# Six tiles per superstep off GpSimd's gathers instead of five, two of them copied a superstep ahead

**Trace summary.** One profiled execution on the slowest core, in us unless ns is written; L12 is line 12 of the kernel. 1 busy time (PEld: TensorE's weight loads), 2 busy tenths in 40 slices (PEclk: granted clock), 3 DMA queues, 4 the chain that ended last, 5 costly groups with the idle time before them and its releaser, 6 DMA issues.

```text
span 1889.6 us, 49626 instructions
## 1 busy us (share of the span) xinstructions
PE 1263.9 (67%) x7975; PEld 1163.5 (62%) x7975; DVE 1190.4 (63%) x7020; ACT 1183.9 (63%) x8668; POOL 1407.9 (75%) x1508
## 2 busy tenths in 40 slices
PE   2386786768567576676685666666866867667566
PEld 1375575657557566566575666655756757666566
DVE  6974156566676566666666766766667666666663
ACT  4743337567576676685675766765857667667562
POOL 7777777777777777777777777777777777777773
PEclk9997798779788788787897887877878788788788
DMA  9734643443444444434434444434344444443441
GB/s 336 252 107 146 203 123 110 124 124 108 124 117 117 124 116 117 125 109 124 124 109 125 116 116 124 117 117 124 108 124 116 117 124 116 117 125 108 124 123 55
DMA packets 114705, 242.46 MB, mean 128 GB/s; under 512 B 30295, under 2 KB 64866, under 8 KB 114448
## 3 DMA queue, kind: packets, MB, share of 16 engines
q0 software_dynamic: 71312, 194.78, 35.8%
q1 hardware_dynamic: 41876, 39.06, 6.6%
q10 hardware_dynamic: 1260, 6.40, 0.8%
HBM read 227.31 MB, written 12.81 MB: 127 GB/s over the span
## 4 chain that ended last, share of the span: by engine, by line
ACT 26%; POOL 23%; issue 18%; PE 11%; DVE 10%; ACTq 4%; SPq 3%; DMA 3%; DVEq 1%; POOLq 0%
POOL gath L591 23%; ACT early L946 19%; PE p_sum L710 9%; ACTq L938 3%; DVE typ_comp L1141 2%; ACT L831 2%; SPq L510 2%; DVE early L1281 2%; ACT acc L915 1%; PE p_out L660 1%; DMA early<-h_table 1%; DMA gath<-h_table,src_now 1%; ACT L827 1%; DVEq L1268 1%; DVE M L1165 1%
## 5 line engine op out<-in xcount | busy, mean ns | idle before, releaser
L591 POOL DMA_INDIRECT gath<-h_table,src_now x1420 | 1342.3, 945 | 432.7 <-issue 427.2
L710 PE MATMUL p_sum<-M,gath 128*128 128x128 f32 x6400 | 928.4, 314 | 458.7 <-DMA gath<-h_table,src_now 129.8
L710 PEld LDWEIGHTS p_sum<-M,gath 128*128 128x128 f32 x6400 | 901.1, 228 | 492.5 <-issue 397.6
L946 ACT COPY early<-hT 128x2 f32 x8064 | 786.7, 190 | 217.1 <-issue 216.5
L1281 DVE TENSOR_TENSOR early<-hT,p_wide 128x2 f32<-128x2 f32 x5376 | 408.4, 153 | 49.5 <-issue 46.8
L1260 DVE TENSOR_TENSOR acc<-acc,p_sum 128x256 f32 x269 | 113.1, 421 | 461.9 <-PE p_sum L710 262.2
L1165 DVE TENSOR_TENSOR M<-here,p_wide 128x768 f32<-128x768 f32 x269 | 256.5, 954 | 9.2
L915 ACT COPY acc<-acc 128x2048 f32<-128x2048 f32 x24 | 45.6, 1901 | 255.3 <-DVE acc L1260 255.3
L660 PE MATMUL p_out<-basis_sb,acc 128*128 128x256 f32 (+1 forms) x784 | 183.9, 389 | 5.5 <-DVE acc L1260 5.2
L660 PEld LDWEIGHTS p_out<-basis_sb,acc 128*128 128x128 f32 (+1 forms) x784 | 152.5, 195 | 30.4 <-issue 7.4
L1155 DVE TENSOR_TENSOR here<-dloc,p_wide 128x192 f32<-128x192 f32 x269 | 94.3, 350 | 32.2 <-issue 31.3
(11 more groups left out here) (111 smaller groups left out, 618.3 us busy)
## 6 DMA issues: line engine op xcount, KB each, us to landing
gath<-h_table SPq DMA_DIRECT2D x2688, 1.0 KB
gath<-h_table,src_now POOLq DMA_INDIRECT x1420
hT<-in_x SPq DMA_DIRECT2D x8, 768.0 KB, 10.4
h_table<-hT ACTq DMA_DIRECT2D x8, 768.0 KB, 7.5
x_nt<-in_x SPq DMA_DIRECT2D x48, 128.0 KB
h_nt<-h_table SPq DMA_DIRECT2D x48, 128.0 KB
early<-h_table SPq DMA_DIRECT2D x48, 128.0 KB, 3.6
out<-y_nt SPq DMA_DIRECT2D x48, 128.0 KB, 2.6
```

The costliest lines, as they stand in the source:

```text
L591: pool.indirect_dma_start(to, None, table, bass.IndirectOffsetOnAxis(ap=index, axis=0)).then_inc(semaphore, 16)
L710: last = nc.tensor.matmul(p_sum[j % MS][:, half * P:(half + 1) * P], rows_at(s, j)[:, t, half * P:(half + 1) * P], M[:, j % MS, t, :, :].r ...
L946: done = nc.scalar.copy(gT[i][:, :, e:e + 1], hT[:, :, bass.ds(at[k], 1)])
```

**Timings so far.**

| what | value |
|---|---|
| time, median of 3 runs | 1890.5 us (1890.44 to 1890.95) |
| profiled execution: its time / its span | 1891.36 us / 1889.6 us |
| granted TensorE clock, mean | 0.836 |
| PE / PEld busy | 1263.9 us (67%) / 1163.5 us (62%) |
| DVE busy | 1190.4 us (63%) |
| ACT busy | 1183.9 us (63%) |
| POOL busy | 1407.9 us (75%) |

**Reference program.**

```
h = relu(layernorm(x))                                   # 6250 nodes x 256
W = einsum('rb,bio->rio', comp, basis)                   # 8 relations from 4 bases
msgs = einsum('ni,rio->nro', h, W)[src, edge_types]      # 206250 edges, sorted by dst
agg = segment_sum(msgs, dst, num_segments=6250)
h2 = gelu(agg + h @ loop_w + h_bias + h)
out = x + layernorm(h2) * ln_gamma + ln_beta
```

**Modification.** Six column tiles instead of five: two in group 3, two in group 7, one in group 9 and one in group 10 (before: two in group 7, one in 9, two in 10). The two of group 3 are copied in the superstep before (`copy_ahead` on ScalarE, `AHEAD_STEPS` on VectorE); the first of them in superstep 2, and the last serve superstep 24. ScalarE copies 14 chunks in a superstep (12 before), VectorE 10 (8 before). `here` has two buffers and is made one step ahead of its `M`. SyncE lists the next superstep's columns at the end of a superstep, and begins its 128 rows ahead of the store of the second node tile. `row_at` moves into hT's memory, the sixth column buffer into dstT's.

```diff
-    COL_TILES = ((7, GT - 2), (7, GT - 1), (9, GT - 1), (10, GT - 2), (10, GT - 1))
+    COL_TILES = ((3, GT - 2), (3, GT - 1), (7, GT - 2), (7, GT - 1), (9, GT - 1), (10, GT - 1))
-    DVE_TILES, ACT_TILES = (0, 3), (1, 2, 4)
-    DVE_STEPS = tuple((n,) for n in range(8))
-    TURNS = ((6, (0, 1)), (8, (2,)), (10, (3, 4)))
+    AHEAD_ACT, AHEAD_DVE, FULL_DVE, FULL_ACT, SHARED, LAST_ACT = range(len(COL_TILES))
+    EARLY = (AHEAD_ACT, AHEAD_DVE)
+    DVE_CHUNKS = [(FULL_DVE, c) for c in range(CHUNKS)] + [(SHARED, c) for c in range(CHUNKS // 2)]
+    ACT_CHUNKS = [(SHARED, c) for c in range(CHUNKS // 2, CHUNKS)] + [
+        (i, c) for i in (FULL_ACT, LAST_ACT) for c in range(CHUNKS)]
+    DVE_STEPS = (0, 1, 2, 3, 4, 5)
+    AHEAD_STEPS = (6, 7, 8, 10)
+    TURNS = ((2, (AHEAD_ACT, AHEAD_DVE)), (6, (FULL_DVE, FULL_ACT)), (8, (SHARED,)), (10, (LAST_ACT,)))
...
-        here = sb("here", [P, GT, WIN])
+        here = sb("here", [P, 2, GT, WIN])
...
-                return tiles_in(LAST_G, j) if j < LAST_G else 0
+                return tiles_in(LAST_G, j) - len([1 for i in EARLY if j == COL_TILES[i][0]]) if j < LAST_G else 0
...
+                def superstep(s, more):
+                    list_rows(s)
+                    hold(sp, s_agg, s * SG - SG + (SP_TILE[0] + 1))
+                    hold(sp, s_rnow, (s - COL0) * 16 + 16)
+                    fetch_rows(s, 0, LOADS)
+                    store_and_load(1, s - 1)
+                    fetch_rows(s, LOADS, 3 * LOADS)
+                    hold(sp, s_aheadd, (s - COL0) * CHUNKS + CHUNKS)
+                    hold(sp, s_aheada, (s - COL0) * CHUNKS + CHUNKS)
+                    list_ahead(s + 1)
+                    fetch_rows(s, 3 * LOADS, P)
+                    store_and_load(0, s)
+                    if more:
+                        hold(sp, s_cold, (s - COL0) * NDC + NDC)
+                        hold(sp, s_cola, (s - COL0) * NAC + NAC)
+                        list_columns(s + 1)
...
-                    list_columns(s)
-                    list_rows(s)
-                    hold(sp, s_agg, s * SG - SG + (SP_TILE[0] + 1))
-                    fetch_rows(s)
-                    store_and_load(s)
...
-                copy_columns(s, 2, 8)
+                copy_columns(s, 2, 7)
                 stage_half(s, 0, GT, after)
                 act_gelu(act, 0, s - 1, P)
+                copy_columns(s, 7, 8)
+                act_std(act, 0, s - 1, P)
                 copy_columns(s, 8, 9)
-                act_std(act, 0, s - 1, P)
-                copy_columns(s, 9, 10)
                 act_affine(act, 0, s - 1, P, True)
+                copy_columns(s, 9, NAC)
                 act_gelu(act, 1, s - 1, P)
-                copy_columns(s, 10, 11)
+                copy_ahead(s, 0, 1)
                 act_std(act, 1, s - 1, P)
-                copy_columns(s, 11, NAC)
+                copy_ahead(s, 1, 2)
                 act_affine(act, 1, s - 1, P, True)
+                copy_ahead(s, 2, 3)
                 if after > GT:
                     stage_half(s, GT, SG, after)
                 shift(s)
+                copy_ahead(s, 3, CHUNKS)
...
+                    if j + 3 < groups:
+                        make_here(s, j + 3)
+                    elif groups == SG:
+                        make_here(s + 1, j + 3 - SG)
+                    listed = load_list(s, j)
+                    if j == 0:
+                        copy_columns(j, listed)
                     if not first:
                         flush(s, j, off[j])
```

More of the change, by code:

```diff
@@ L69, in build_rgcn @@
     CHUNKS = P // LOADS
-    DVE_TILES, ACT_TILES = (0, 3), (1, 2, 4)
-    DVE_STEPS = tuple((n,) for n in range(8))
-    DVE_CHUNKS = [(i, c) for i in DVE_TILES for c in range(CHUNKS)]
-    ACT_CHUNKS = [(i, c) for i in ACT_TILES for c in range(CHUNKS)]
-    TURNS = ((6, (0, 1)), (8, (2,)), (10, (3, 4)))
+    AHEAD_ACT, AHEAD_DVE, FULL_DVE, FULL_ACT, SHARED, LAST_ACT = range(len(COL_TILES))
[6 more added lines that the diff above has]
+    TURNS = ((2, (AHEAD_ACT, AHEAD_DVE)), (6, (FULL_DVE, FULL_ACT)), (8, (SHARED,)), (10, (LAST_ACT,)))
     NEV = len(TURNS)
@@ L80, in build_rgcn @@
     NDC, NAC = len(DVE_CHUNKS), len(ACT_CHUNKS)
+    HALF_P = P // 2
     assert sorted(i for _, tiles in TURNS for i in tiles) == list(range(NCT))
+    assert NDC == len(DVE_STEPS) and len(AHEAD_STEPS) == CHUNKS and all(COL_TILES[i][0] < LAST_G - 1 for i in EARLY)
     OFF = 16
@@ L168, in build_rgcn @@
         assert late + (SG - GS) * GT * D <= HALVES * N
-        gT = [early[:, i * D:(i + 1) * D].rearrange("p (h e) -> p h e", h=HALVES) for i in range(len(COL_TILES))]
+        gT = [(early[:, i * D:(i + 1) * D] if i < 5 else dstT[:, EB * P - D:EB * P]).rearrange("p (h e) -> p h e", h=HALVES)
+              for i in range(NCT)]
         stage_h = [early[:, i * D:(i + 1) * D] for i in range(STAGES)]
-        assert max(STAGES, len(COL_TILES)) * D <= 5 * NW
+        assert max(STAGES, NCT - 1) * D <= 5 * NW
         col_act = dstT[0:1, 0:NAC * LOADS].bitcast(I32)
-        assert (NAC + NDC) * LOADS <= EB * P
+        assert (NAC + NDC + 2 * CHUNKS) * LOADS + D <= EB * P
         xr = sb("xr", [REST_N, D])
         col_dve = dstT[0:1, NAC * LOADS:(NAC + NDC) * LOADS].bitcast(I32)
+        col_at = (NAC + NDC) * LOADS
+        next_act = dstT[0:1, col_at:col_at + P].bitcast(I32)
+        next_dve = dstT[0:1, col_at + P:col_at + 2 * P].bitcast(I32)
         bn = sb("bn", [P, CR, 6])
@@ L191, in build_rgcn @@
         src_now = sb("src_now", [P, ST], I32)
-        row_at = sb("row_at", [S_LAST, P], I32)
+        rows_end = late + (SG - GS) * GT * D
+        row_at = hT_mem[0:S_LAST, rows_end:rows_end + P].bitcast(I32)
+        assert rows_end + P <= HALVES * N
         row_now = sb("row_now", [1, P], I32)
@@ L206, in build_rgcn @@
         PAIR = ((0, P), (1, P))
+        LAST_STEPS = (0, 1, 3)
         LAST_TILES = PAIR + ((REST, REST_N),)
@@ L292, in build_rgcn @@
         s_colsa = sem("s_colsa")
+        s_nextd = sem("s_nextd")
+        s_nexta = sem("s_nexta")
+        s_aheadd = sem("s_aheadd")
+        s_aheada = sem("s_aheada")
         s_tp = sem("s_tp")
@@ L359, in with_columns, with with_turn, copies_ahead @@
             return not isinstance(s, int) or COL0 <= s < S_LAST
+        def with_turn(s, n):
+            return with_columns(s) or (n == 0 and isinstance(s, int) and s == S_LAST)
+        def copies_ahead(s):
+            return not isinstance(s, int) or BUILD <= s < S_LAST
         def rows_at(s, j):
@@ L492, in list_columns, with list_ahead, fetch_rows @@
             def list_columns(s):
[L494 to L501, removed]
+                for e0, (i, a, n) in ((0, (FULL_DVE, 0, P)), (P, (SHARED, 0, HALF_P))):
+                    sp.dma_start(col_dve[0:1, e0:e0 + n], edges(s, COL_TILES[i], a, n)).then_inc(s_colsd, 16)
+                for e0, (i, a, n) in ((0, (SHARED, HALF_P, HALF_P)), (HALF_P, (FULL_ACT, 0, P)),
+                                      (HALF_P + P, (LAST_ACT, 0, P))):
+                    sp.dma_start(col_act[0:1, e0:e0 + n], edges(s, COL_TILES[i], a, n)).then_inc(s_colsa, 16)
+            def list_ahead(s):
+                sp.dma_start(next_dve, edges(s, COL_TILES[AHEAD_DVE], 0, P)).then_inc(s_nextd, 16)
+                sp.dma_start(next_act, edges(s, COL_TILES[AHEAD_ACT], 0, P)).then_inc(s_nexta, 16)
+            def fetch_rows(s, first, last):
                 j, t = SP_TILE
-                for p0 in range(0, P, LOADS):
+                for p0 in range(first, last, LOADS):
                     _, at = nc.values_load_multi_w_load_instructions(
@@ L525, in _, with store_and_load @@
                 sp.wait_ge(s_rtab, 16)
[L527 to L531, removed]
+                def store_and_load(q, s):
+                    sp_store_nt(sp, q, s - 1, s * STEP - STEP + q * P, P)
+                    sp_load_nt(sp, q, s * STEP + q * P, P)
+                def superstep(s, more):
[14 more added lines that the diff above has]
+                        list_columns(s + 1)
+                list_ahead(COL0)
+                list_columns(COL0)
                 for s in range(1, COL0):
@@ L536, in _ @@
                             load_block(k)
-                    store_and_load(s)
-                with nc.Fori(COL0, S_LAST, engines=[mybir.EngineType.SP], hint_back_edge=True) as s:
-                    list_columns(s)
-                    list_rows(s)
-                    hold(sp, s_agg, s * SG - SG + (SP_TILE[0] + 1))
-                    fetch_rows(s)
-                    store_and_load(s)
+                    store_and_load(0, s)
+                    if s < COL0 - 1:
+                        store_and_load(1, s)
+                with nc.Fori(COL0, S_LAST - 1, engines=[mybir.EngineType.SP], hint_back_edge=True) as s:
+                    superstep(s, True)
+                superstep(S_LAST - 1, False)
+                store_and_load(1, S_LAST - 1)
                 for q, rows in PAIR:
@@ L701, in group @@
```

(97 more changed lines are left out.)

**Forecast.** GpSimd was taken to bound the loop: 23 tiles fewer at 1.25 us each save 28.8 us, down to 1861.7 us. With a little of the gain lost where in-order engines meet, it predicted 1864 us, range 1860 to 1888.

**Effect.** The edit cost 3.2% of the run time.

The changed kernel takes 1952.1 us (median of 4 runs, 1948.4 to 1953.0) against 1890.6 us before: a ratio of 1.032, 95% interval 1.031 to 1.0335. It is slower by 61.4 us where 26.5 us of gain were forecast. The profiled execution's span is 1951.3 us against 1889.6 us.

What follows compares the result with a forecast made beforehand.

Steps and rivals of the forecast that it cites:

- GpSimd bounds the loop, and loses 28.8 us of work: GpSimd's gathers, 1.25 us a tile, set the superstep of 75.0 us; 23 tiles fewer save 28.8 us if other engines keep up.
- VectorE has 7.3 us of spare waits for two chunks of 8.3 us: VectorE's two added chunks (8.3 us) barely fit its 7.3 us a superstep of waits for TensorE, with some index loads hidden.
- ScalarE's 8 us fit into its 11.4 us of waits: ScalarE's two added chunks, 8 us a superstep, fit its 11.4 us wait for the last flush ahead of the shift.
- The last column tile ends earlier, and SyncE's rows stop holding group 8: Group 10 is turned sooner; SyncE's rows, for which TensorE waited 84.3 us in all, begin ahead of the second store.
- An earlier `here` hides 0.35 us of index loads in ten steps: On VectorE, making `here` earlier may hide 0.35 us of index loads in each of ten steps, leaving about 2.5 us.
- The counter-case: Index loads aren't hidden, VectorE's own sequence becomes the ring: 76.0 us a superstep, about 1911 us; slower by over 0.2%: 0.20.

**Why the prediction was wrong.**

**The main cause.** The kernel became slower because the change lengthened a ring that was already nearly as long as GpSimd's work. A ring is work in which each piece waits for the one before it, round to the same piece of the next superstep. Here it is: shift, ScalarE's chunks up to the square root of the second node tile (`act_std`), VectorE's work up to the eviction (its copy of the last group's turned rows into `gath`), that group's matmuls, last flush, shift. VectorE's own queue from one eviction to the next is a second way round, of nearly the same length. A superstep grew from 74.6 to 77.1 us, 50.0 us of the 61.7 us between the two profiled spans. With the changed kernel's copies only put in another order (ScalarE's chunks ahead all between the second tile's affine and the shift, VectorE's chunk of step 8, the ninth of the superstep's eleven groups, behind the eviction) the superstep fell to 73.7 us and the kernel to 1876.5 us, 0.990 of the kernel before as it ran beside it (1894.8 us). The rest of the change, SyncE's order, the earlier `here` and the memory, stood in that kernel as well, and the granted clock was 0.822 in it against 0.819 in the changed kernel and 0.836 before, so these didn't make the kernel slow. In the other direction, one chunk added to VectorE's step 8 in the kernel before made it 1939.3 us, 1.024 times as long; the superstep grew by 2.2 us for 2.7 us of copies, so that the ring had at most some 0.5 us to spare.

**GpSimd bounds the loop, and loses 28.8 us of work: half right.** It did issue 23 gathers less, at 1.25 us each. But the forecast hung on the other engines keeping up, and they were at the limit. Before, GpSimd waited for TensorE for 4.0 us in 1500 us, and 19 of 20 shifts followed the one before in 73.5 to 75.0 us: GpSimd's 60 x 1.25 = 75.0 us and the ring were nearly equal. Two rings of one length look like one bound, and the profile names the one whose wait came last. GpSimd's own period was rightly priced: with the copies in the other order the superstep came down to 73.7 us, its 59 x 1.25 = 73.75 us. By the Trainium skill, Perfetto Trace Analysis, "Identifying the Most-Contended Engine", the engine with the highest occupancy is the one to optimize first; that was GpSimd, at 75%. This case bears it out only in part: with the changed kernel GpSimd still had the highest busy share, 71%, and a tile taken off it in each superstep went with a loss of 61 us; it brought a gain, of 18 us, only with the copies in the other order.

**VectorE has 7.3 us of spare waits for two chunks of 8.3 us: this step failed.** The waits for TensorE were counted as spare time. From the shift of superstep 3 to the last shift VectorE's waits for TensorE ahead of its flushes came to 142.2 us; 115.7 us of that stood ahead of the last flush of a superstep (5.8 us in each) and only 26.5 us (1.3 us in each) ahead of the others. The wait ahead of the last flush starts with VectorE's own eviction of the last group's rows, and at most one `here` of 0.35 us stood behind that eviction and ahead of the flush in VectorE's queue. More work in front of the eviction moves this wait; it doesn't use it: after the change it was still 107.7 / 20 = 5.4 us. VectorE's own work, the superstep less its waits for other engines, went from 74.6 - (142.2 + 94.2) / 20 = 62.8 us to 77.1 - (107.7 + 29.9 + 9.3) / 20 = 69.8 us. Of these 7.0 us more, 4.5 us went into waits that could be used, most of them for ScalarE's square roots (94.2 to 29.9 us in all), which the prediction had not counted; the other 2.5 us made the superstep longer. The price was too low as well: the prediction's terms, two chunks less the loads that the earlier `here` hides, give 8.3 - 3.5 = 4.8 us; those loads were hidden for some 2.3 us, and VectorE's gap between the last instruction of a superstep and the first of the next grew by 1.7 us (1.40 to 3.10 us, means of 20). By the Trainium skill, DVE: scalar operands, raw-bit mode, write accounting and state across instructions, "Flops that outlive an instruction", VectorE's queue is one in-order queue; the trace agrees: the eviction came at 972.84 us, behind the copies of 962.70 us and the coefficients.

**ScalarE's 8 us fit into its 11.4 us of waits: wrong as well.** That wait stands in front of the shift, and of the four chunks that ScalarE now copies ahead one stands right behind the shift and one ahead of the second square root, so that 12 chunks lie between the two in place of 11. So ScalarE's wait shrank only from 227.6 to 160.1 us while the superstep grew. With ScalarE's chunks ahead all moved behind that square root, and nothing else, the kernel took 1931.6 us, 20 us less than the changed one; with VectorE's step-8 chunk moved behind the eviction, and nothing else, 1926.8 us. Each alone left the other way as the limit.

**The last column tile ends earlier, and SyncE's rows stop holding group 8: the second is right, the first bought nothing.** TensorE's wait for SyncE's rows, 84.3 us, is not in the trace after. The last tile was copied and turned early (962.4 us), but VectorE came to evict it only at 972.8 us, so its wait was only moved.

**An earlier `here` hides 0.35 us of index loads in ten steps: near in size, but in seven steps only.** From the start of `here` to the flush the steps 1 to 7 took 2.75 to 2.87 us before, each averaged over 20 supersteps; from the start of `M`, with `here` behind it, 2.16 to 2.55 us after. That hides 0.21 to 0.61 us a step, about 2.3 us in all and not 3.5 us. Step 0 did not get shorter (5.80 and 6.01 us), and steps 8 and 10 had no chunk before.

**The counter-case** was named: VectorE's own sequence as the ring, 76.0 us a superstep and 1911 us. It came near the mechanism, as that sequence is one of the two ways round, but its condition, index loads that aren't hidden, held only in part. In the changed kernel the way through ScalarE was the longer by 0.4 and 1.0 us (VectorE's waits for the two square roots in the superstep read). Its 76.0 us were too short by 1.1 us a superstep, as it still let the 7.3 us be used, and it left out the start: 9.8 us of the 61.7 us were lost by the shift of superstep 3. ScalarE's four chunks in front of the shift of superstep 2 don't account for that by themselves: with ScalarE's and VectorE's chunks both reordered in the loop and these four left where they were, that shift came at 354.44 us, 1.4 us later than before. How the 9.8 us divide was not tried.

**What to carry to other kernels.**

Idle time of an in-order engine is spare only for work that can stand inside the wait: ask who starts the wait's end. If the engine's own earlier instruction does, work in front of that instruction doesn't use the wait but lengthens the loop: here by 2.2 us for 2.7 us of copies. Before work is moved from the bounding engine, follow the loop once from the last instruction of a superstep to the same one of the next and compare its length with the bound; where they are equal, taking work off the bound gives nothing until what stands in order on the loop is taken off as well. Put copies that nobody needs soon behind the instruction that releases the next engine, not in front of it.

**What the runs showed of the hardware.**

VectorE's gap at the loop's turn differed between the kernels. In the kernel before, whose body ends with an `M`, the first instruction of a superstep came 1.39 to 1.48 us after it, over 20 turns. In the changed kernel, with a chunk's copies at the end, the gap was 2.91 to 3.27 us, and 2.73 to 3.82 us in the four kernels with its copies in another order. The chunk at the end is not the whole reason: with 31 of the 32 columns of step 3 left out, the body still ended with a chunk, and the gap was 1.90 to 1.99 us. The reason was not tried.

The last group's matmuls ran at the lower clock in the superstep read of either kernel. In the changed kernel TensorE had been idle for 10.96 us until the eviction; the 24 matmuls behind it took 5.50 us, with a granted clock of 0.51 from 973.60 to 979.30 us (the level of 1.2 GHz), where 24 matmuls of the same form took 2.84 us at 944.67 us, in a stretch with a granted clock of 1.00 (2.4 GHz). In the kernel before TensorE had been idle for 4.13 us and the 24 matmuls took 4.97 us, with 0.57 from 942.20 to 947.30 us. By these rows they take an estimated 2.1 us (before) and 2.7 us (after) more of the ring than at the higher level. That is not what the change cost: from the start of the eviction to the last flush it was 6.48 us before and 6.06 us after, averaged over 20 supersteps.
